# Value rows of the main keys as two products of 64 rows by 64 columns, in place of one of 128 by 128

**Profiler page.** One profiled execution on the slowest core, in us unless ns is written; L12 is line 12 of the kernel. 1 busy time (PEld: TensorE's weight loads), 2 busy tenths in 40 slices (PEclk: granted clock), 3 DMA queues, 4 the chain that ended last, 5 costly groups with the idle time before them and its releaser, 6 DMA issues.

```text
span 707.4 us, 20892 instructions; the slowest of 8 cores (703.8 to 707.4 us)
## 1 busy us (share of the span) xinstructions
PE 624.9 (88%) x6432; PEld 551.7 (78%) x6432; DVE 550.2 (78%) x2111; ACT 435.7 (62%) x1133; POOL 413.9 (59%) x723
## 2 busy tenths in 40 slices
PE   5999999999995399999997499999999999991557
PEld 3888888888884299999996388888888888670456
DVE  3689999899897766666664588898888988469995
ACT  3888888888883144444442288888787878331421
POOL 5334677777788545555550757788788863320714
PEclk9999999999997599999999699999999999996566
DMA  4213122120000022232224212222111110000000
GB/s 89 57 35 95 53 91 74 47 68 24 23 17 16 23 62 69 69 75 70 72 70 39 56 45 76 67 73 76 31 35 30 31 30 5 1 1 0 2 1 16
DMA packets 36095, 32.08 MB, mean 45 GB/s; under 512 B 6944, under 2 KB 29987, under 8 KB 35987
## 3 DMA queue, kind: packets, MB, share of 16 engines
q1 hardware_dynamic: 30672, 21.12, 10.7%
q0 software_dynamic: 4320, 8.86, 5.7%
q10 hardware_dynamic: 995, 0.77, 0.4%
HBM read 23.70 MB, written 7.01 MB: 43 GB/s over the span
## 4 chain that ended last, share of the span: by engine, by line
PE 48%; DVE 12%; issue 3%; DMA 2%; ACT 1%; another core or an unknown queue 1%; POOL 0%; DVEq 0%; ACTq 0%; POOLq 0%
PE S L1021 9%; PE S L1263 9%; PE B L1274 9%; PE B L1060 4%; PE PT L1038 4%; DVE U L2114 2%; DVE i L2001 2%; DMA Xg<-x_rows,order 1%; PE B L1076 1%; PE B L1054 1%; PE PT L1252 1%; PE B L1011 1%; PE B L1001 1%; PE S L1163 1%; PE B L1002 1%
## 5 line engine op out<-in xcount | busy, mean ns | idle before, releaser
L1021 PE MATMUL S<-Kbd,G 128*128 128x308 f32 x512 | 162.4, 441 | 2.8 <-ACT G L778 2.8
L778 ACT ACTIVATE G<-B,bq 32x128 f32<-32x128 f32 x256 | 92.0, 359 | 56.2 <-PE B L1011 51.5
L648 POOL DMA_INDIRECT Xg<-x_rows,order x71 | 72.2, 1017 | 66.0 <-PE PT L1252 59.1
L1519 DVE TENSOR_TENSOR E<-S,mx 128x512 f32<-128x512 f32 (+1 forms) x256 | 108.4, 465 | 0.4
L1021 PEld LDWEIGHTS S<-Kbd,G 128*128 128x128 f32 x512 | 88.2, 192 | 23.9 <-issue 3.5
L1508 DVE TENSOR_REDUCE mx<-S 128x8 f32<-128x616 f32 x128 | 100.0, 781 | 8.7 <-PE S L1021 7.9
L808 ACT ACTIVATE PTs<-PT 128x512 f32<-128x512 f32 (+1 forms) x192 | 93.8, 522 | 6.2 <-PE PT L1038 3.9
L786 ACT ACTIVATE E<-E 128x616 f32<-128x616 f32 x128 | 91.8, 717 | 6.3 <-DVE E L1519 3.3
L619 POOL DMA_INDIRECT YG<-y_rows,slot_i x64 | 63.2, 987 | 31.2 <-DMA y_rows<-ysb 16.5
L1060 PE MATMUL B<-Vbd,PTs 128*64 128x18 f32 x2048 | 79.7, 211 | 0.4 <-ACT PTs L808 0.4
L1038 PE MATMUL PT<-ident,E 128*128 128x128 f32 x512 | 78.0, 274 | 1.4 <-issue 1.1
(11 more groups left out here) (265 smaller groups left out, 1320.9 us busy)
## 6 DMA issues: line engine op xcount, KB each, us to landing
y_rows<-ysb SPq DMA_DIRECT2D x71, 64.0 KB
w<-in_w SPq DMA_DIRECT2D x16, 256.0 KB, 3.3
ctxT<-in_ctxT SPq DMA_DIRECT2D x64, 58.0 KB, 2.1
X<-in_x SPq DMA_DIRECT2D x8, 256.0 KB, 3.1
x_rows<-shared SPq DMA_DIRECT2D x32, 64.0 KB, 1.9
Xg<-x_rows,order POOLq DMA_INDIRECT x71
YG<-y_rows,slot_i POOLq DMA_INDIRECT x64
wqp<-in_wqp SPq DMA_DIRECT2D x4, 256.0 KB
```

Of the source, the lines that this page charges most:

```text
L648: nc.gpsimd.indirect_dma_start(out=Xg[b % NX][:], out_offset=None, in_=x_rows, in_offset=bass.IndirectOffsetOnAxis(ap=order[:, b:b + 1], a ...
L778: cp = nc.scalar.activation(QZ[tile.par][rows, q, :], B6[rows, 0:P], ACT.Identity, bias=bq[l][rows, 0:1])
L1021: mm = nc.tensor.matmul(SB[b][:, q % 2, 0:QH * LK], QZ[tile.par][:, q, :], Kbd[tile.par][:].rearrange("p h k -> p (h k)"), start=True, sto ...
L1519: sub = nc.vector.tensor_tensor(e, sc[:, :, :, k0:k1], mq[:, :, :, None].to_broadcast([P, 2, QH, k1 - k0]), ALU.subtract)
```

**Starting point.**

| | us |
|---|---|
| median of 3 runs | 707.62 |
| lowest and highest of them | 707.31, 740.57 |
| the profiled execution's own time | 709.25 |
| its span, slowest core (core 3) | 707.4 |
| spans of the 8 cores | 703.8 to 707.4 |

**Task.**

```python
kh = (k @ Wk + bk).reshape(B, LKV, HEADS, D_K).transpose(0, 2, 1, 3)
vh = (v @ Wv + bv).reshape(B, LKV, HEADS, D_K).transpose(0, 2, 1, 3)
attn = softmax(einsum('bhqd,bhkd->bhqk', qh, kh) * scale)
out = einsum('bhqk,bhkd->bhqd', attn, vh)
```

**Change tried.** The product L1001 becomes two. Each has 64 of the main context columns as its stationary side and as its moving side 64 of the 128 columns of `wva`: those of the even heads for partitions 0 to 63, those of the odd heads for partitions 64 to 127. `V_PS` shrinks to 64 columns. ScalarE's copy reads these 64 columns, which now lie side by side, in place of runs of 8 with 8 between them.

```diff
-        V_PS, VR_PS, XR_PS, LG_PS = B6[:, 256:384], B6[0:RW, 384:512], B6[:, 256:384], B6[:, 208:208 + EXPERTS]
+        V_PS, VR_PS, XR_PS, LG_PS = B6[:, 256:256 + D // 2], B6[0:RW, 384:512], B6[:, 256:384], B6[:, 208:208 + EXPERTS]
...
-                        heads = V_PS[KM * u:KM * u + KM, :].rearrange("p (g j u v) -> p g j u v", g=2, u=2, v=DK)[:, :, :, u, :]
+                        heads = V_PS[KM * u:KM * u + KM, :].rearrange("p (g j v) -> p g j v", g=2, v=DK)
...
-                    nc.tensor.matmul(V_PS, ctxT[tile.par][:, 0:2 * KM], wva[l][:], start=True, stop=True)
+                    for u in range(2):
+                        rows = slice(KM * u, KM * u + KM)
+                        nc.tensor.matmul(V_PS[rows, :], ctxT[tile.par][:, rows],
+                                         wva[l][:].rearrange("c (h u v) -> c h u v", u=2, v=DK)[:, :, u, :], start=True, stop=True)
                     nc.tensor.matmul(VR_PS, ctxT[tile.par][:, 2 * KM:2 * KM + RW], wva[l][:], start=True,
                                      stop=True).then_inc(s["v_proj"], 1)
```

**After the run.** Run time went up by 1.9%.

The changed kernel takes 721.2 us (median of 4 runs, 720.5 to 721.4), the kernel before 707.6 beside it (4 runs): a ratio of 1.0194, with an interval of 1.018 to 1.021. That is +13.6 us, where +9.4 was forecast, and whether it passes 2% is not settled, since the interval lies on both sides of it. The profiled execution took 721.4 us with a span of 719.6 on core 4, against 709.25 and 707.4 before. In some executions, whatever the kernel, four of the cores (0 to 3 or 4 to 7) take longer in layer 1 than the other four; in the profiled one of the kernel before it is cores 0 to 3, a little, and where it matters I read cores 4 to 7.

The account below looks back on a forecast made before the run. TensorE was taken to bound both attentions. Layer 0's +4.2 and layer 1's +6.7, less 1.5 for covered waits, gave +9.4 us on 707.6: 717.0 us, range 709 to 722 (this case's own about 712 to 721).

Parts of the forecast that it names:

- what bounds it: Both attentions go at TensorE's pace, 40.00 of 40 us busy in layer 0 and 49.53 of 50 in layer 1.
- the passage: Switching between wide and narrow products around the value rows: in 0.09, out 0.16 us; net +0.21 us a tile behind wide products.
- the eight columns in layer 0: Value rows behind L1110's 8 moving columns, layer 0 from step 3: an existing weight wait disappears, leaving +0.12 us a tile.
- the layout of the operand: Rival, 9%: moving side read in runs of 8 columns streams at half speed, +0.11 us a tile, 724.0 us in all.
- the moving side costs: Sign of error in the value rows: the four records more than 0.035 us apart on average within a slot pair.
- Packing pays: Rival, 8%: no drain at the value rows, two products at 0.12 us against 0.22, -6.4 us, 701.2 us.
- the sum of layer 0: Attention of layer 0: 28 tiles at 0.12 and 4 at 0.21 us, +4.2 us, none of it covered.
- VectorE and ScalarE gain slack with every step that grows: In the attentions, both engines get more room as TensorE's steps lengthen; no size was given.
- Nothing else moves: Rest of the kernel: same DMAs and waits, 64 more products; experts and memory layer keep their time.
- the sum of layer 1: Attention of layer 1: 32 tiles at 0.21 us make 6.7 us, less 1.5 taken off.
- covered waits: Layer 1: longer value rows eat TensorE's existing waits for VectorE's `On`; 1.5 us taken off, with 0 and 3 as ends.
- The wait for `OTs`: Layer 1, at L1076, 0.32 us and not 0.22: it stays, appearing in steps where the wait for `On` goes.

**Why the prediction was right in direction and short in size.**

**Right: what bounds it.** The attentions go at TensorE's pace; each hundredth added there came out at the end.

**Right: the passage.** In +0.09 (457.16 to 457.69), forecast 0.09. From L1003 to L990 0.56, forecast 0.55 to 0.60: four records 0.26, where the terms give 0.24 up to the next start, and L1005 0.30 for 0.32. The two runs with an added pair show it without the exchange: 0.46 us in layer 1 between wide products, 0.12 beside narrow ones. It is a price of the passage and not of the narrow products. That TensorE drains there is the reading of it; what is shown is the time, that no weights are loaded in it, and that it goes with the neighbours' shape.

**Right: the eight columns in layer 0.** +0.13 at the place and +0.12 a plain step, where the sum had 0.12. (The sum took off 0.09 for a wait that the rows give as 0.08; the hundredth changes nothing.)

**Right: the layout of the operand** counts for nothing, and ScalarE's copy did not change. The four records take 0.065 us each up to the next product, above the 0.035 that the prediction had named as a sign that the moving side costs; the run with adjacent columns, 0.26 us all the same, shows that it is not the layout. "Packing pays" fell for this place, though it holds within a shared passage: 0.11 us a tile.

**Wrong: the sum of layer 0**, +6.8 for +4.2. The step that failed reads "VectorE and ScalarE gain slack with every step that grows" and "Nothing else moves: the same DMAs, the same waits". I counted VectorE's and ScalarE's slack as room and left GpSimd out of it. The prediction had `v_evac` move with the copy of the projection ahead of it, and that is so, but both move against GpSimd, which goes on at its own pace through its routing work: the turned output comes 0.11 us later, ScalarE's three copies with it, and the casts 0.07. That was enough for them to start beside L608, about 0.5 us in each of five steps (0.56 in the run with the idle write), 2.4 to 2.8 us in all. The earlier trace rows showed VectorE and GpSimd both busy in this stretch, and their order in time was to be had from the trace of before: the casts started 0.08 us ahead of L608, and L1781 was held in one step already.

**Right by luck: the sum of layer 1.** +5.3 us against 6.7 - 1.5 = 5.2. The 6.7 was near: on cores 4 to 7, where TensorE shows no such wait, the section grew by 6.3. The 1.5 taken off for covered waits belonged to cores 0 to 3 of one execution and is not a property of the kernel: there the growth was 4.3 on average and 3.5 on core 3, whose rows I had read. The wait for `OTs` did stay, but it is no matter of some steps: on core 5 L1076 took 0.32 us in 28 of its 31 steps of layer 1 before, and L1079 in all 29 counted after.

**What is left of the difference.** 13.6 less 9.4 is 4.2. By the sections, 2.6 come from layer 0 and 0.1 from layer 1, less 1.1 that the experts gave back (a section without a changed instruction, whose length differs by more than that between runs). The other 2.6 are differences between cores and executions: the slowest core grew by 12.2 and the mean core by 11.0, 1.2; and the profiled execution lay 1.6 us above the median before and 0.2 after, 1.4. A part of these is the same thing again, core 3's 199.8 us in layer 1 before against 197.0 on cores 4 to 7. How much cannot be told, as only that one execution of the kernel before has a trace.

The stated range had a slip as well: 64 tiles at 0.08 with 3 us taken off give 709.7 us as its low end, and not about 712. The measured 721.2 lies at its upper end.

**What to carry to other kernels.**

Before splitting a product into narrower ones, look at its neighbours in time, not only at its own records: here a pair of 64 by 64 costs 0.12 us among narrow products and 0.36 to 0.46 among wide ones, against 0.22 for the wide product it replaces. And when a change delays a copy that VectorE waits for, look at what GpSimd does in the next tenth of a microsecond: slack as a share of busy time says nothing of a pair of operations that must not overlap. A change of hundredths of a microsecond can be tried by itself, by adding an idle operation of that size to the kernel before. Before a wait is taken off as covered, look whether the other cores of the trace have it.

**What the hardware did that I had not expected.**

A VectorE cast of 128 by 8 elements from SBUF to SBUF takes 0.16 us alone and up to 0.73 beside a GpSimd product of 0.70; a VectorE operation on integers (L1784) did the same, 0.66 for 0.16, and in the kernel before L1781, 0.54. VectorE's copy of the logits out of PSUM kept its 0.15 inside such a product in the kernel before (123.36, with the product from 123.29 to 124.00). Narrow fp32 products take 0.04 us a record at the head of a narrow group (100.84 to 101.00) and 0.065 between wide ones (457.69 to 457.95), for the same shape and data; the time from the last of them to the next product is counted in.
